# Third layer's cross-attention as one block: similarity, attended row, projection, normalisation and router batch by batch

### What does this kernel compute?

```python
    def _L2_xattn_ref(encoder_hc, decoder_hq, w_sim, b_sim, W_qv, b_qv):
        ...
        w1, w2, w3 = (w_sim[:d], w_sim[d:2 * d], w_sim[2 * d:])
        Sim = (encoder_hc @ w1)[:, :, None] + (decoder_hq @ w2)[:, None, :] + jnp.einsum('bid,bjd->bij', encoder_hc * w3, decoder_hq) + b_sim[0]
        A = jax.nn.softmax(Sim, axis=2)
        hq_hat = jnp.einsum('bij,bjd->bid', A, decoder_hq)
        Batt = jax.nn.softmax(jnp.max(Sim, axis=2), axis=1)
        hc_bar = jnp.einsum('bi,bid->bd', Batt, encoder_hc)[:, None, :]
        hc_hat = jnp.broadcast_to(hc_bar, encoder_hc.shape)
        feats = jnp.concatenate([encoder_hc, hq_hat, encoder_hc * hq_hat, encoder_hc * hc_hat], axis=-1)
        hcq = feats @ W_qv + b_qv
        return hcq
```

### What was edited?

`similarity`, `attended_row` and `project_parts` and the calls of `layernorm` and `project_rows` behind them become one function, `encode`, one block that goes batch by batch. Its streams take the scores of batch b + 1, transposes and attended context of batch b, the projection of batch b - 1, and normalisation and router of batch b - 2 in turn. The first term of the similarity is computed on VectorE from rows. The row maxima are reduced per batch through two small matmuls; the weighted mean is a set of one-column matmuls on `xn`. The product of tokens and mean is no longer formed: the mean scales the fourth block of the projection's weights, which is added to the first block, so six instead of eight matmuls make a tile. GpSimd adds the projection's bias. The weights are loaded in the second layer's expert stage, and the normalised rows are stored batch by batch (four stores for one, so a later wait counts to 96 for 48).

```diff
+def encode(nc, name, xn, xnT, cT, crow, arrived, weights, x, xd, s_xd, logits, ident, ones):
+    w3, bsim, w1, w, bb, wr, loaded = weights
+    E = wr.shape[2]
+    RING = (2, 0, 1, 2)
...
         sc = [st.ps(f"sc{i}", [P, S]) for i in range(2)]
         tp = [st.ps(f"tp{i}", [P, S]) for i in range(2)]
+        ring = [st.ps(f"ring{i}", [P, S]) for i in range(3)]
+        small = st.ps("small", [P, S])
...
         @block.sync
         def _(sp):
+            for g in range(B):
+                sp.wait_ge(s_norm, QT * (g + 1))
+                sp.dma_start(rows(xd[g * S:(g + 1) * S, :]), xn[:, g * QT:(g + 1) * QT, :]).then_inc(s_xd, 16)
+        @block.gpsimd
+        def _(pool):
+            pool.wait_ge(*loaded)
+            for t in range(NT):
+                nc.gpsimd.tensor_tensor(x[:, t, :], x[:, t, :], bb[:, :], ALU.add).then_inc(s_b, 1)
         @block.tensor
         def _(pe):
             def scores(b):
+                ...
+            def turn(b):
+                ...
+            def attend(b):
+                pe.wait_ge(s_at, turns(b))
                 for c in range(DC):
+                    if b >= 2:
+                        pe.wait_ge(s_x, QT * (b - 2) + 2 + c)
                     for j in range(QT):
+                        last = nc.tensor.matmul(ring[c][:, :], crow[:, b * QT + j, c * P:(c + 1) * P], AT[:, j, :],
                                                 start=(j == 0), stop=(j == QT - 1))
                     last.then_inc(s_hq, 1)
+            def largest(b):
+                pe.wait_ge(s_mx, b + 1)
+                if b >= 3:
+                    pe.wait_ge(s_lg, b - 2)
+                nc.tensor.matmul(small[0:1, 0:P], mx[:, b:b + 1], ident[:, :], start=True, stop=True).then_inc(s_bt, 1)
+            def to_all(b):
+                pe.wait_ge(s_nm, b + 1)
+                nc.tensor.matmul(small[:, P:P + 1], ones[0:1, :], nm[0:1, b:b + 1], start=True, stop=True).then_inc(s_bb, 1)
+            def attended(b):
+                pe.wait_ge(s_batt, b + 1)
+                nc.tensor.matmul(small[:, P + 1:P + 2], ones[:, :], bs[:, b:b + 1], start=True, stop=True)
+                for c in range(DC):
+                    for t in range(QT):
+                        m = b * QT + t
+                        last = nc.tensor.matmul(small[:, P + 2 + c:P + 3 + c], xn[:, m, c * P:(c + 1) * P],
+                                                batt[:, m:m + 1], start=(t == 0), stop=(t == QT - 1))
+                last.then_inc(s_hc, 1)
+            def project(b):
+                pe.wait_ge(s_xh, DC * (b + 1))
+                pe.wait_ge(s_wc, b + 1)
+                for t in range(QT):
+                    m = b * QT + t
+                    if t == 0 and b >= 1:
+                        pe.wait_ge(s_x, QT * b)
+                    if t in (1, 2) and b + 1 < B:
+                        pe.wait_ge(s_ev, DC * (b + 1) + t)
+                    if t == 3:
+                        pe.wait_ge(s_x, QT * b + 1)
+                    n, i = slice(m * P, (m + 1) * P), slice(t * P, (t + 1) * P)
+                    out = ring[RING[t]][:, 0:D]
+                    for c in range(DC):
+                        nc.tensor.matmul(out, hqT[:, b % 2, c, i], w[:, DC + c, :], start=(c == 0), stop=False)
+                    for c in range(DC):
+                        nc.tensor.matmul(out, xhT[:, b % 2, c, i], w[:, 2 * DC + c, :], start=False, stop=False)
+                    for c in range(DC):
+                        last = nc.tensor.matmul(out, xnT[:, c, n], wc[:, b % 2, c, :], start=False, stop=(c == DC - 1))
+                    last.then_inc(s_p, 1)
+            def turn_norm(g):
+                ...
+            def router(g):
+                ...
+            pe.wait_ge(*loaded)
+            pe.wait_ge(*arrived)
+            scores(0)
+            for b in range(B + 2):
+                if b + 1 < B:
+                    scores(b + 1)
+                if b < B:
+                    largest(b)
+                    turn(b)
+                    to_all(b)
+                    attend(b)
+                    attended(b)
+                if b >= 2:
+                    turn_norm(b - 2)
+                if 1 <= b <= B:
+                    project(b - 1)
+                if b >= 2:
+                    router(b - 2)
         @block.vector
         def _(dve):
             own = InOrder(dve, s_own)
+            def own_part(b):
+                for t in range(QT):
+                    m = b * QT + t
+                    last = nc.vector.tensor_tensor_reduce(junk[:, t, :], xn[:, m, :], w1[:, :], 1.0, 0.0, ALU.mult,
+                                                          ALU.add, e1[:, m:m + 1])
+                own.after(last)
+            def score_rows(b):
+                for t in range(QT + 1):
+                    ...
+                r = slice(b * QT, (b + 1) * QT)
+                own.after(nc.vector.scalar_tensor_tensor(msum[:, r], mcol[:, r], bsim[:, 0:1], e1[:, r], ALU.add, ALU.add))
+                nc.vector.tensor_reduce(mx[:, b:b + 1], msum[:, r], AX.X, ALU.max).then_inc(s_mx, 1)
+            def minus_largest(b):
+                dve.wait_ge(s_bt, b + 1)
+                own.after(nc.vector.tensor_reduce(nm[0:1, b:b + 1], small[0:1, 0:P], AX.X, ALU.max))
+                nc.vector.tensor_scalar(nm[0:1, b:b + 1], nm[0:1, b:b + 1], -1.0, None, ALU.mult).then_inc(s_nm, 1)
+            def keep_largest(b):
+                dve.wait_ge(s_bb, b + 1)
+                nc.vector.tensor_copy(negm[:, b:b + 1], small[:, P:P + 1]).then_inc(s_negm, 1)
+            def product(b):
+                ...
+            def weigh(b):
+                dve.wait_ge(s_hc, b + 1)
+                own.after(nc.vector.reciprocal(rec[:, b:b + 1], small[:, P + 1:P + 2]))
+                own.after(nc.vector.tensor_scalar(hc[:, b, :], small[:, P + 2:P + 2 + DC], rec[:, b:b + 1], None, ALU.mult))
+                for c in range(DC):
+                    last = nc.vector.scalar_tensor_tensor(wc[:, b % 2, c, :], w[:, 3 * DC + c, :], hc[:, b, c:c + 1],
+                                                          w[:, c, :], ALU.mult, ALU.add)
+                last.then_inc(s_wc, 1)
+            def add(b):
+                for t in range(QT):
+                    m = b * QT + t
+                    dve.wait_ge(s_b, m + 1)
+                    dve.wait_ge(s_p, m + 1)
+                    nc.vector.tensor_tensor(x[:, m, :], x[:, m, :], ring[RING[t]][:, 0:D], ALU.add).then_inc(s_x, 1)
+            def spread(g):
+                ...
+            def normalize(g):
+                ...
+            def keep_logits(g):
+                ...
+            dve.wait_ge(*loaded)
+            for b in range(2):
+                enter(b)
+            own_part(0)
+            score_rows(0)
+            own_part(1)
+            for b in range(B + 2):
+                if b >= 3:
+                    keep_logits(b - 3)
+                if b + 1 < B:
+                    score_rows(b + 1)
+                if b < B:
+                    minus_largest(b)
+                if b >= 2:
+                    spread(b - 2)
+                if b < B:
+                    keep_largest(b)
+                if b + 2 < B:
+                    enter(b + 2)
+                    own_part(b + 2)
+                if b >= 2:
+                    normalize(b - 2)
+                if b < B:
+                    product(b)
+                    weigh(b)
+                if 1 <= b <= B:
+                    add(b - 1)
+            keep_logits(B - 1)
         @block.scalar
         def _(act):
...
+            def shares(b):
+                r = slice(b * QT, (b + 1) * QT)
+                act.wait_ge(s_negm, b + 1)
+                nc.scalar.activation(batt[:, r], msum[:, r], ACT.Exp, bias=negm[:, b:b + 1], accum_out=bs[:, b:b + 1]
+                                     ).then_inc(s_batt, 1)
...
+            exps(0)
+            for b in range(B + 2):
+                if b + 1 < B:
+                    exps(b + 1)
+                if b < B:
+                    turned(b)
+                    shares(b)
                 if b >= 2:
+                    root(b - 2)
+                if b < B:
+                    attended(b)
+                if b >= 2:
+                    norm_turned(b - 2)
...
+        logits2, weights2 = later.sb("logits", [P, NT, 17]), later.sb("weights", [P, NT, 1])
+        with Stage(nc, "L1y") as early:
+            crow = early.sb("crow", [P, NT, D])
+            w3, bsim, w1 = early.sb("w3", [P, 3, DC]), early.sb("bsim", [P, 1]), early.sb("w1", [P, D])
+            wqv, bqv, wr = early.sb("wqv", [P, 4 * DC, D]), early.sb("bqv", [P, D]), early.sb("wr", [P, DC, 17])
+            with Stage(nc, "L1f") as st:
...
+                slot_experts(nc, "L1fe", xd, (s_xd, 32), ys, at, (wa, wd, s_wa, s_wd), a["L1_w1"], a["L1_w2"],
+                             ACT.Gelu_apprx_tanh, ident, a["L1_bias"], (wk, x, xn, xnT),
```

(195 more changed lines are left out.)

41 lines of the change are left out of this document (13 added, 28 removed).

### What does the profiler show before the change?

The page is one execution under the profiler, slowest core; times in us unless marked ns, Lnnn a source line. Parts: engine busy times, 40 slices in busy tenths (PEclk is TensorE's granted clock), DMA queues, the critical chain, the costliest instruction groups (busy, mean ns, idle before and its releaser), DMA issues. The chain is left out here.

```text
span 3019.7 us, 35730 instructions
## 1 busy us (share of the span) xinstructions
PE 2470.8 (82%) x11480; PEld 1571.6 (52%) x11480; DVE 1522.5 (50%) x4453; ACT 950.0 (31%) x2193; POOL 563.2 (19%) x700
## 2 busy tenths in 40 slices
PE   6799963569629999999669977685995799689999
PEld 3334432446415666666436654273583233368888
DVE  5277755542455555555431124334455678465555
ACT  3256632122234545445311112101123477300100
POOL 3022200034302222222112220002353221000000
PEclk9889986679859999999869987786997899889999
DMA  6532100411220000000022330002524522000001
GB/s 222 179 84 69 54 6 5 143 47 64 86 106 1 1 1 1 1 1 1 26 94 90 119 119 0 5 12 72 145 78 147 151 80 64 21 11 18 18 18 36
DMA packets 156495, 180.99 MB, mean 60 GB/s; under 512 B 19076, under 2 KB 133904, under 8 KB 155916
## 3 DMA queue, kind: packets, MB, share of 16 engines
q1 hardware_dynamic: 135368, 132.17, 14.0%
q0 software_dynamic: 14176, 40.08, 4.2%
q10 hardware_dynamic: 6768, 6.45, 0.6%
HBM read 133.50 MB, written 45.14 MB: 59 GB/s over the span
## 5 line engine op out<-in xcount | busy, mean ns | idle before, releaser
L2080 POOL TENSOR_SCALAR L1a_prob<-L1a_prob,L1a_rec 128x128 f32<-128x128 f32 (+3 forms) x128 | 143.5, 1121 | 493.3 <-DVE L1a_rec L2004 484.3
L543 DVE CUSTOM_DVE_ANT_0 L0at_junk<-L0at_sq,L_neg_q 128x512 bf16<-128x512 f32 x256 | 167.8, 688 | 79.9 <-PE L0at_sq L440 79.9
L1984 DVE CUSTOM_DVE_ANT_0 L1a_prob<-L1a_sq,L1x_am 128x128 f32<-128x128 f32 (+3 forms) x256 | 112.7, 486 | 153.3 <-PE L1a_sq L1864 153.3
L539 DVE TENSOR_REDUCE L3at_rowmax<-L3at_sq 128x1 f32<-128x512 f32 x256 | 161.2, 684 | 52.6 <-PE L3at_sq L440 51.8
L2486 PE MATMUL L3fm_pp<-L3f_w,norm 128*128 128x256 f32 x768 | 168.5, 380 | 0.0
L2486 PE MATMUL L3fm_pp<-L3f_w,L3fm_hT 128*128 128x256 f32 x768 | 168.3, 383 | 0.0
L2094 ACT ACTIVATE L1a_prob<-L1a_prob,L1a_neg 128x128 f32<-128x128 f32 (+3 forms) x256 | 140.2, 550 | 88.9 <-DVE L1a_en L1994 88.9
L590 ACT ACTIVATE L0at_prob<-L0at_sk 128x512 f32<-128x512 f32 x256 | 139.2, 598 | 65.2 <-PE L0at_sk L467 63.5
L2486 PEld LDWEIGHTS L3fm_pp<-L3f_w,L3fm_hT 128*128 128x128 f32 x768 | 147.5, 192 | 21.1 <-issue 0.6
L2486 PEld LDWEIGHTS L3fm_pp<-L3f_w,norm 128*128 128x128 f32 x768 | 145.4, 191 | 19.4
L590 ACT ACTIVATE L3at_prob<-L3at_sk 128x512 f32<-128x512 f32 x256 | 134.4, 602 | 43.3 <-PE L3at_sk L464 42.9
(11 more groups left out here) (559 smaller groups left out, 4922.1 us busy)
## 6 DMA issues: line engine op xcount, KB each, us to landing
L1f_wa<-in_L_w SPq DMA_DIRECT2D x8, 1024.0 KB, 9.4
L1f_wd<-in_L_w SPq DMA_DIRECT2D x8, 1024.0 KB, 6.0
L0at_qs<-q_parts SPq DMA_DIRECT2D x96, 64.0 KB, 2.4
L0at_ks<-k_parts SPq DMA_DIRECT2D x96, 64.0 KB, 2.4
token_rows<-norm SPq DMA_DIRECT2D x3, 2048.0 KB, 8.9
L3at_qs<-q_parts SPq DMA_DIRECT2D x96, 64.0 KB, 2.3
L3at_ks<-k_parts SPq DMA_DIRECT2D x96, 64.0 KB, 2.3
L3f_w<-in_L_W SPq DMA_DIRECT2D x24, 256.0 KB, 2.8
```

The costliest lines, as they stand in the source:

```text
L539: ins = nc.vector.tensor_reduce(dst, sq[k % NS][:, :], AX.X, ALU.max)
L543: ins = nc.vector.tensor_tensor_reduce(junk[:, k % 2, :], sq[k % NS][:, :], masks["neg_q"][:, (n // NG) * QT + t, :], 1.0, 3.0 * BIG, ALU. ...
L1984: nc.vector.tensor_tensor_reduce(prob[:, n % 2, h, tri_at(t)], sq[h][:, AT[t]:AT[t] + (t + 1) * P], am[:, n // NP, tri_at(t)], 1.0, 3.0 * BIG,
L2080: ins = nc.gpsimd.tensor_scalar(u, u, rec[:, 1, t:t + 1], None, ALU.mult)
```

### What were the times without the change?

| what | value |
|---|---|
| time, median of 3 | 3021.33 us (3020.47 to 3023.12) |
| the profiled execution | 3021.46 us, span 3019.7 us |
| TensorE busy | 2470.8 us, 82% of the span |
| VectorE busy | 1522.5 us, 50% |
| ScalarE busy | 950.0 us, 31% |
| GpSimd busy | 563.2 us, 19% |
| stages that the change touches | about 1822 to 2059 us of the span |

### What was expected?

TensorE was taken to bound the block: 146 us of work and 20 us idle make about 166 us for 237, saving 71 us and a few more at stage changes left out, so 2948 us, between 2928 and 2968 us.

### Faster or slower?

New time over old: 0.9752, so faster.

| what | before | after |
|---|---|---|
| time, median | 3021.33 us (3020.47 to 3023.12) | 2945.35 us (2943.3 to 2949.16) |
| ratio after/before | | 0.9752, 95% interval 0.9739 to 0.9764 |
| span of the profiled execution | 3019.7 us | 2944.1 us |
| instructions | 35730 | 35563 |
| TensorE busy over the span | 2470.8 us | 2431.5 us |

The kernel became 76 us faster. The busy times by stretch (us, then PE, PEld, DVE, ACT and POOL busy, granted clock, DMA share, GB/s) of the kernel after: the end of the layer before, the new block, the routing behind it. PE is TensorE and PEld its loading of weights, DVE is VectorE, ACT ScalarE and POOL GpSimd.

The account below looks back on a forecast made before the run.

Parts of the forecast that it names:

- The forecast's 237 us: Third layer's similarity, attended row, projection, normalisation and router before the change, 1822 to 2059 us: TensorE busy 180.9, idle 56.
- TensorE sets the pace in these stages: Third layer, similarity to router: TensorE sets the pace where it has work, busy 180.9 of 237 us.
- After idling, TensorE's clock is low; denser work gets more: Same stretch: granted clock 0.60 and 0.62 after idling against 0.99 in the dense projection; denser, interleaved work should get more.
- TensorE's work left, 146 us: TensorE's work in the new block: 160 us at old clocks, some 133 us as bound with denser work; 146 taken.
- Idle time, 20 us: TensorE's idle time left in the new block: start, copy waits and tail, 24 us at most, 20 where copies hide.
- The waits for ScalarE's copies: In each batch, transposes and attend wait for ScalarE's copies: about 3 us per batch (2.20 + 0.69 us before).
- The tail: End of the block: the last batch's normalisation, transposes and router follow one another, about 9 us counted as idle time.
- VectorE doesn't bound it: Third layer's block: VectorE had 76 us and ScalarE 38 us of work, so neither bounds it.
- The loads sent in the second layer are small beside its matmuls: Second layer: the third layer's loads now sent there are small beside its matmuls; no size given.
- The way to slower, engines taking turns, 3031 us: Block: in-order queues make engines take turns, 133 + 76 + 38 = 247 us, kernel near 3031 us; slower had chance 0.03.

### Why was the prediction right, and where its terms were off?

The forecast was 2948 us, and 2945.35 us were measured: 76 us less, a ratio of 0.9752 (0.9739 to 0.9764). The main cause is the interleaving of batches on TensorE, the engine that sets the pace. With the same 568 TensorE instructions executed batch after batch instead, the kernel took 2995.8 us: in the two traces TensorE was busy for 167.1 instead of 137.3 us and idle for 41 instead of 19 us, at a granted clock of 0.78 instead of 0.93. So order alone is worth some 43 us by the medians (52 us in the traces). The kernel without interleaving is still 32 us faster than the one before. That is of the size of two smaller parts: the mean folded into the weights (with that undone, 13.7 us more TensorE time and as much more in the block) and the weights loaded ahead (alone in the kernel before, 16 us less). These were measured in different kernels, so their sum is no exact account. What the first similarity term on VectorE, the fewer matmuls for the row maxima and the stage ends left out are worth by themselves was not tried.

The time came out 3 us from the forecast partly by luck: of its two terms, TensorE's work was 6 us too high and the idle time 2 us too low, and larger errors inside each cancelled. The forecast's 237 us began at 1822 us, with 2.8 us of the layer before still on TensorE; the stretch between the same two matmuls with the same margins takes 162.3 us after, against a forecast of 166.

- **TensorE sets the pace in these stages.** Right. Eight instead of six matmuls for a tile cost the block their full 13.7 us, with the idle time unchanged at 19 us.
- **After idling, TensorE's clock is low; denser work gets more.** Right over a stretch, but not wait by wait. The granted clock was 0.80 before, 0.93 after and 0.78 without interleaving. Projection instructions that take 1.03 us in groups of four took 1.91 us behind the waits of the uninterleaved order, though in its first batch 1.10 us. The Trainium skill, "TensorE: Matmul & The Clock Gate", section "What's actually happening", has two levels, 1.2 and 2.4 GHz; the trace agrees, with 1.91 and 1.03 us near a factor of two.
- **TensorE's work left, 146 us.** 6 us too much: 137.3 us in the block and the 2.8 us of the layer before, 140.1 us, were measured. The 146 us were a choice between 160 us, with none of the clock given back, and 133 us, with all of it, and rested on no row of their own. The one-column matmuls were priced at 15.5 us at the old clock, with part of that expected back; 64 of them took 7.7 us and the other 8 took 1.1 us, since they now stand between dense matmuls. The router's went from 13.8 to 9.1 us. Scores and attended context together were to give up to 12 us; the attended context gave 6.1 us (34.6 to 28.5 us) and the scores nothing (32.2 to 33.0 us).
- **Idle time, 20 us.** 22.2 us were measured over the same stretch (162.3 - 140.1), but for other reasons. The start cost 2.9 us, as forecast. The waits for ScalarE's copies were 4.6 us in all instead of 8 to 12. The tail was named rightly but holds 4.9 us of idle time instead of 9: of the 10.4 us behind the last projection and the router of the batch before it, the rest is transposes and router, which count as work. In their place stood waits that the forecast didn't have: 4.1 us for the normalisation of the last batch but one, when no more scores or context were left to fill in, and 3.8 us among the first scores. The errors nearly cancel.
- **VectorE doesn't bound it.** Right for the block as a whole (69.7 us busy of 156), wrong for its start. There VectorE's row products took 0.94 us while GpSimd added the bias, and 0.42 us without; with the additions later the block was 3.6 us shorter. The Trainium skill, "SBUF — State Buffer", section "Who interferes with whom", says that a VectorE instruction with two SBUF inputs, or in a two-port mode, contends with a GpSimd instruction that reads SBUF, while a reduction on trn2 does not. The trace agrees for the row products, which have two SBUF inputs (936 for 420 ns), and for the reductions, here from PSUM (686 and 691 ns). The scalings slowed too (954 for 541 ns); whether they ran in a two-port mode no run shows.
- **The loads sent in the second layer are small beside its matmuls.** Nearly right: they come with about 1 us. From the first of the experts' last 128 matmuls to the layer's last transposes it is 60.0 us before, and 60.6 to 61.2 us in the five kernels that send the loads just ahead of it. The last transposes began 3.35 us later in the changed kernel, but 2.5 us of that were there before the loads were sent, and no other of the kernels shows them.
- **The way to slower, engines taking turns, 3031 us.** Overstated. Even without interleaving the kernel took 2995.8 us: within one batch the engines still overlap, and the fold and the loads stay.

What is left of the span's 75.6 us beyond the block's 74.7 us is about 1 us: the block starts 3.35 us later, and behind it 4.25 us are gained. The stretch from the routing to the routed experts took 110 to 114 us in all six kernels, and no cause for these microseconds was tried.

### To carry to other kernels

Where several stages each leave the bounding engine waiting for a chain on other engines, run the stages over batches with the next batch's dense work ahead of each wait. The gain can be larger than the waits removed, since TensorE's work behind waits can also run at the lower clock: here 22 us of waits and 30 us of clock. Price a small matmul by the clock of the place where it will stand, and look for what fills the last batches, where the interleaving runs dry. When a forecast adds up work and idle time, take both over the same stretch, and count what the engine does inside a tail as work.

### What was not expected of the hardware?

GpSimd's additions of the bias cost VectorE nearly as much as they saved it where both ran at once. In the kernel before, VectorE did the 16 additions itself:

```profile
L2341 DVE TENSOR_TENSOR x<-x,L2p_bb 128x256 f32<-128x256 f32 x16 | 5.5, 417 | 6.5 <-DMA L2p_bb<-in_L_bqv 6.5
```

GpSimd took 12.6 us for them, and meanwhile VectorE's own operations on SBUF about doubled (0.42 to 0.94 us four times, 0.54 to 0.95 us four times, 0.49 to 0.99 us twice: 4.7 us in all). Moved behind the first half of the first attended context, the additions took 12.4 us, and the block was 3.6 us shorter. There too some of VectorE's operations grew (one of the two products 1.19 for 0.69 us, the two scaled weights 1.87 for 0.88 us), but VectorE had waited 4.0 and 2.7 us ahead of the products.
